# A 3-row accumulating product of a fused graph layer, made 128 rows deep with zeros

### Which function is being tuned?

```python
def _phi(x, proj):
    u = jnp.einsum('bshd,md->bshm', x, proj)
    sq = 0.5 * jnp.sum(jnp.square(x), axis=-1, keepdims=True)
    return jnp.exp(u - sq) * (1.0 / np.sqrt(M)) + EPS_ATT
phi_q = _phi(q, proj)        # 6250 nodes, 8 heads, 256 features
z = jnp.einsum('bshm,bhm->bsh', phi_q, phi_k.sum(axis=1))
attn = jnp.einsum('bshm,bhmk->bshk', phi_q, kv) / z[..., None]
...
x = x + _L0_gnn_ref(xn, ...) + _L0_mix_ref(xn[None], ...)[0]
```

### What was edited?

The block of ones and the three buffers for the norms become 128 rows high. VectorE clears the three buffers once, after the last key product and ahead of its last two splits, and the first load into each buffer waits for that. The loads still write three rows; the other 125 stay zero. The product's code is the same, with 128 rows as its operands.

```diff
-        ones3 = sb("ones3", [3, 128], BF16)
+        ones3 = sb("ones3", [128, 128], BF16)
...
-        rq[0], rq[1] = cut([QG * P], BF16, 3), cut([QG * P], BF16, 3)
+        rq[0], rq[1] = cut([QG * P], BF16), cut([QG * P], BF16)
...
-        rq[2] = cut([QG * P], BF16, 3)
+        rq[2] = cut([QG * P], BF16)
...
+                v.wait_ge(s("k_u"), H * NT)
+                for k in range(3):
+                    v.memset(rq[k], 0.0).then_inc(s("rows_zero"), 1)
                 split_kv(H - 1)
                 split_rows(H - 1)
...
                     a.wait_ge(s("rows_out"), 16 * h + 16)
-                    a.dma_start(rq[c % 3][:, 0:n], sqd[h, :, first:first + n]).then_inc(s(f"rq_in{c % 3}"), 16)
+                    if c < 3:
+                        a.wait_ge(s("rows_zero"), c + 1)
+                    a.dma_start(rq[c % 3][0:3, 0:n], sqd[h, :, first:first + n]).then_inc(s(f"rq_in{c % 3}"), 16)
```

### Where does the old version spend its time?

One profiled execution on the slowest core, in us unless ns is written; L12 is line 12 of the kernel. 1 busy time (PEld: TensorE's weight loads), 2 busy tenths in 40 slices (PEclk: granted clock), 3 DMA queues, 4 the chain that ended last, 5 costly groups with the idle time before them and its releaser, 6 DMA issues. The chain is left out here.

```text
span 3593.8 us, 58132 instructions
## 1 busy us (share of the span) xinstructions
PE 2718.9 (76%) x20079; PEld 2215.4 (62%) x20080; DVE 2122.2 (59%) x4764; ACT 1298.6 (36%) x2527; POOL 2275.2 (63%) x1291
## 2 busy tenths in 40 slices
PE   6760399999999999999991999999737006069870
PEld 5640288888888866666661899999726006047650
DVE  6467465555555556666665777777467556356552
ACT  3650144444444433333333444444255202044440
POOL 1417007787778777787887888888888742523206
PEclk9985699999999999999995999999969555579985
DMA  8550405354555444454447444444575840233315
GB/s 224 172 161 1 95 2 72 56 74 67 67 72 67 64 72 63 62 71 64 59 61 118 62 57 68 63 58 65 78 120 70 155 112 0 59 111 97 97 48 144
DMA packets 490032, 290.13 MB, mean 81 GB/s; under 512 B 271177, under 2 KB 470783, under 8 KB 488698
## 3 DMA queue, kind: packets, MB, share of 16 engines
q0 software_dynamic: 355392, 135.73, 29.2%
q1 hardware_dynamic: 80419, 97.70, 9.6%
q10 hardware_dynamic: 53886, 52.55, 5.8%
HBM read 224.05 MB, written 59.83 MB: 79 GB/s over the span
## 5 line engine op out<-in xcount | busy, mean ns | idle before, releaser
L1006 POOL DMA_INDIRECT gacc<-gather_table,gidx x792 | 1699.4, 2146 | 391.9 <-issue 317.5
L1303 DVE TENSOR_TENSOR arena<-arena 126x768 bf16<-126x768 bf16 (+1 forms) x420 | 424.6, 1054 | 158.0 <-PE bank L1880 158.0
L1178 DVE SCALAR_TENSOR_TENSOR arena<-bank,acc 125x256 bf16<-125x256 f32 x400 | 169.6, 424 | 363.1 <-PE bank L1761 363.1
L1540 ACT ACTIVATE arena<-bank,arena 125x256 f32<-125x256 f32 x400 | 189.6, 474 | 506.6 <-DVE arena L1178 444.9
L1880 PE MATMUL bank<-arena 126*128 126x150 bf16 x1260 | 286.7, 233 | 79.3 <-DVE arena L1303 79.3
L1766 PE MATMUL bank<-arena,xt 128*125 128x256 f16 x2400 | 329.4, 274 | 5.3 <-ACT arena L1540 5.3
L1777 PE MATMUL bank<-xa,arena 125*128 125x257 f16 x2400 | 329.8, 273 | 2.2 <-DVE arena L1183 1.8
L1766 PEld LDWEIGHTS bank<-arena,xt 128*125 128x125 f16 x2400 | 285.8, 138 | 37.5 <-ACT arena L1540 5.6
L1851 PE MATMUL bank<-arena 128*125 128x257 bf16 x2400 | 291.4, 276 | 4.4 <-DVE arena L1232 2.7
L1833 PE MATMUL bank<-xt,arena 128*128 128x500 f16 (+1 forms) x1248 | 290.0, 368 | 0.2 <-DMA arena<-mix_query_weights 0.2
L1890 PE MATMUL bank<-xa,arena 125*125 125x260 bf16 x1500 | 282.8, 274 | 0.0
(11 more groups left out here) (365 smaller groups left out, 5641.9 us busy)
## 6 DMA issues: line engine op xcount, KB each, us to landing
xt<-in_L_ffn_w_dram SPq DMA_DIRECT2D x16, 1024.0 KB, 9.5
gacc<-gather_table,gidx POOLq DMA_INDIRECT x792, 6.4
arena<-in_x_dram ACTq DMA_DIRECT2D x20, 560.0 KB
gacc<-gather_table SPq DMA_DIRECT2D x20, 507.8 KB
expert_out<-gacc SPq DMA_DIRECT2D x16, 500.0 KB
expert_rows<-gacc SPq DMA_DIRECT2D x8, 896.0 KB
arena<-expert_rows SPq DMA_DIRECT2D x16, 448.0 KB
mix_key_weights<-xa SPq DMA_DIRECT2D x8, 768.0 KB, 6.0
```

The source lines that it names most:

```text
L1006: pool.indirect_dma_start(out=gacc[:, k, j, :], out_offset=None, in_=table, in_offset=bass.IndirectOffsetOnAxis(ap=gidx[k][:, BLK * b + j: ...
L1178: v.scalar_tensor_tensor(sqj[j % 2], forms[:, D:2 * D], -0.5 / 16, acc[:, t, :], ALU.mult, ALU.mult, accum_out=nk[j % 4]).then_inc(s("sq_k ...
L1303: v.tensor_tensor(onehot, iota_h[0:QN * SL, None, 0:width].broadcast_to([QN * SL, GRP, width]), key[:, :, None].broadcast_to([QN * SL, GRP ...
L1540: a.activation(ex[j % 4], bank[j % 2][0:P, 0:D], ACT.Exp, bias=nk[j % 4]).then_inc(s("k_exp"), 1)
```

### What were the times without the change?

| what | value |
|---|---|
| median time of 3 runs | 3584.92 us (3584.08 to 3585.75) |
| profiled execution, its own time | 3595.45 us |
| its span | 3593.8 us |
| TensorE busy | 2718.9 us (76%) |
| VectorE busy | 2122.2 us (59%) |
| ScalarE busy | 1298.6 us (36%) |
| GpSimd busy | 2275.2 us (63%) |
| query products of 128 rows (L1833) | x1248, 290.0 us |
| products of `attend` (L1851) | x2400, 291.4 us |
| products of 3 rows (L1837) | x208, 275 to 382 ns each |
| gathers of neighbour rows (L1006) | x792, 1699.4 us |

### Did it help?

Change in run time: +0.47%.

The change makes the kernel slower: 3603.99 us median of 6 runs (3600.24 to 3609.41) against 3586.95 us for the kernel before (6 runs, 3584.08 to 3592.43). The ratio is 1.0047, with a 95% interval of 1.0034 to 1.0061, or some 17 us.

A forecast was written before the change was run, and what follows sets the result against it. The prediction took GpSimd's strand of gathers to close the middle of the kernel, so TensorE's 42 us would mostly become waiting: 3585 - 1 = 3584 us, range 3574 to 3591 us. If TensorE set the end, 3543 us.

The forecast's parts named there:

- TensorE's gain: Query stage: 128 rows hide both weight loads of the norm product, giving back about 0.21 us x 208 = 44 us.
- the 2 us that it allowed for a later start of the stage: Query stage's start: three clears and the later first load cost perhaps 2 us, leaving TensorE about 42 us earlier.
- The end hangs on GpSimd's gathers: Middle of the kernel: GpSimd's gathers, addition, store and read-back close it, so nearly none of TensorE's 42 us reaches the end.
- The slower surroundings come earlier, not longer, so this about cancels: Gathers sharing the chip: GpSimd makes 46 instructions per 100 us beside queries, 39 beside the one-hot stage; net 1 us faster.
- waits for nothing of the queries: GpSimd's strand of gathers, up to the read-back at 2829.19 us, runs on its own issue, independent of the query stage.
- The way to slower that the prediction named: VectorE's last mix work moves under some twenty gathers, each 0.5 us longer: 10 us, 3595 us; slower by over 0.2%: 0.11.

### Why was the prediction wrong?

The prediction was no change, 3584 us, and the kernel became 17 us slower. Most of its steps held.

**TensorE's gain: right.** It took the row count to be why the three-row weights could not load under the product before them, and forecast 44 us. The norm products' stretch went from 612.5 to 564.0 us, 48.5 us less, and the wait of that weight load, 83.4 us over 208 of them, is gone. Only the 2 us that it allowed for a later start of the stage were too few: in the profiled execution it began 10 us later, 6 of them ahead of the clears.

**The end hangs on GpSimd's gathers: right.** The work of the mix ended 43 us earlier, and TensorE's next wait grew from 228.0 to 281.7 us. The read-back of the gathered sums, which all that follows needs, did not come earlier; it came 15.3 us later.

**"The slower surroundings come earlier, not longer, so this about cancels": this step failed.** It counted GpSimd's instructions per 100 us beside each stage and took the rate beside the queries as fixed; it had said that GpSimd's strand "waits for nothing of the queries". No semaphore makes it wait, but the rate isn't fixed. A gather that starts while VectorE runs `q_lo`, the operation that makes the low half of the query features, waits for the end of that operation. Whether it does is a matter of when the two meet: gathers start every 2.285 us, and `q_lo` comes once for each chunk of up to four tiles of nodes. At 6.10 us a chunk 35 of 226 gathers started under it, about half of them in the last 0.2 us of one of its two operations, and the gathers lost 5.5 us in all. At 5.65 us, the new pace, 48 of 204 did, most of them within 0.11 us of the start of one of its two operations, and the gathers lost 19.6 us. The 792 gathers together took 16.4 us more, and the kernel 17.

**The main cause, shown:** the quicker chunks put the gathers under `q_lo`. Without `q_lo`, TensorE's work unchanged, the changed kernel took 0.9988 of before (0.9975 to 1.0000), and a gather 1990 ns in place of 2078. With 54 unused columns in five of six products of `attend`, the products that use the finished query features, which bring the chunk back to 6.06 us, the changed kernel took 0.9995 (0.9986 to 1.0004). And the three-row kernel, brought to 5.58 us a chunk by narrower products, took 1.0028 (1.0019 to 1.0038) although TensorE streams less: the 128 rows are not what costs. The order of all kernels with an unchanged number of TensorE instructions follows the gathers' busy time in one profiled execution of each: 1692.4 us without `q_lo` (0.9988 of before), 1698.8 with the wider `attend` (0.9995), 1699.4 before, 1707.2 with three rows and narrower products (1.0028), 1715.8 for the change (1.0047).

The Trainium skill, on the page "SBUF — State Buffer" under "Who interferes with whom", says that a VectorE instruction with two inputs in SBUF contends with a GpSimd instruction that reads SBUF, and it calls the port pair that the two share an exclusive lock. The traces agree for `q_lo` against a gather: `q_lo` has both tensors in SBUF, each gather reads its list of indices there, and a gather that starts under it takes 2.38 us on the mean in place of 1.99; VectorE's addition of a finished head, which has one of its tensors in PSUM, delayed none of the 132 gathers that started under it (2.02 us at most). A gather does not hold `q_lo` for its whole length in return: in the trace of before, 163 operations of `q_lo` that began while a gather ran took 0.41 to 0.70 us, 0.66 on the mean. That the shared interface is the reason is the page's account; the runs show which operation it is and how long it holds.

**The way to slower that the prediction named was another.** It had VectorE's last mix work moving under the gathers, for 10 us. The gathers behind the one-hot stage, TensorE's next one after the queries, took 2.7 us more; with those beside it (4.6 more) and those between it and the queries (4.3 less) that makes 3 us, and 14 of the 16.4 us lie beside the queries. The range, 3574 to 3591 us, allowed for 0.2% of such effects; the 14 us that two trains of instructions can trade by a change of pace were not in it.

What stays open: two kernels in which the pace was set by another number of TensorE instructions took longer than the gathers explain, 1.0066 of before with two more products of 500 columns in each chunk of the changed kernel, and 1.0088 with one product fewer in each half of the three-row kernel. TensorE's issue waits in the second expert product (26.6 and 21.4 us in place of 2.9) account for much of that but not for all; in the latter, 9 us of a later read-back and some 12 us more of issue waits in the whole expert stage make about 21 of 32 us. Part of the rest lies in what is compared: the profiled execution of before was 8.5 us slower than the median of its six runs.

### What carries over to other kernels?

Where one engine's train of short instructions sets the end, a quicker neighbour is not neutral: look at what its instructions wait for at the moment they start, and at the pace of both trains, before taking a rate per 100 us as fixed. One added product of 256 columns, 0.1 us in the period of a loop, made this kernel 8 us quicker, so a gain or loss of half a per cent from a small change may belong to the phase and not to the change. Here the place for a cure is the operation that holds the gathers, not TensorE, which had 228 us to spare behind the mix; no run has tried one that keeps the low half of the features.

### What did the runs show of the hardware that was not expected?

- The gathers' delay is a sawtooth: the wait ends with the VectorE operation that was running when the gather started, 0.49 us at most for an operation of 0.67 us. At the start of the stage, where four operations of `q_lo` run back to back, one gather that began under the third waited for the fourth as well and took 3.04 us. A gather under way when `q_lo` begins isn't held: started 0.05 to 0.5 us ahead of it, gathers took 1.97 to 2.02 us.
- A product of three rows among products of 128 costs 0.23 us more than one of 128 rows at full granted clock (half of 6.10 - 5.65): its weights load only when the product before is through, with 0.42 us of wait; with 128 rows, 125 of them zeros, all 208 of these waits went.
- TensorE's waits in a loop with branches went with the number of its instructions far ahead of the loop: the issue wait in the second expert product was 6.3 us with 101 products more, 26.6 us with 202 more and 21.4 us with 208 fewer, and 2.9 to 3.2 us in the five kernels with the count unchanged. The Trainium skill, "Runtime: NRT & Kernel Launch", section "Instruction fetch mechanics", says that instructions are fetched in blocks and that a taken branch to a block not at hand has to wait for it. The waits fit that: in the trace with 202 products more, each of the three longest (5.25, 6.25 and 6.48 us) has one 16 KB transfer of the instruction queue q8 inside it, which lands 1.6, 2.6 and 2.5 us before the wait ends. That the wait is for this block is not shown.
